# Two-layer decoder: cross attention scores as half-depth row groups, identity products in front of TensorE's waits, and a new order of the work

## The edit

1. In a2 the scores of one part are no longer two products with 128 rows of depth and 308 columns, but four with 64 rows (two heads) and 154 columns: rows 0 to 63 write the first bank of the pair and rows 64 to 127 the second, in turn. The eight heads of a part lie in another order in the banks, and `values()` picks them accordingly. xa keeps its full depth.
2. `room()` can put identity products into the bank that a part has just been given, before the part's own wait for data. A block multiplies the 128x128 identity with itself (128 columns), up to four blocks go in one instruction, and the part's own products overwrite them. FILLERS lists 53 parts with 161 blocks in all. So that they stand ahead of the wait, every part now takes its bank first and waits for its data behind that.
3. All numbers of PLAN and LEAN are new, so the order on each engine and the banks change throughout. GpSimd waits for its last product of the linear attention before it spreads the keys of xa.

```diff
--- before.py
+++ after.py
@@ -47,82 +47,96 @@
...
-    "a2_norm.pe": 0.4, "a2_out.dve": 1.67, "a2_out.pe": 3.4, "a2_out.pool": 0.74, "a2_q.act": 0.27,
...
+    "a1.d.dve": 0.63, "a1.e.act": 0.91, "a1.g.0.pool": 1.6, "a1.g.1.pool": 1.84, "a1.g.2.pool": 0.68,
...
+    "a1_out.pe": 2.39, "a1_out.pool": 1.19, "a1_q.act": 0.49, "a1_q.pe": 1.56, "a1_v.act": 1.11,
...
+FILLERS = {
+    (0, 0, ('mix_norm', 0)): 4, (0, 0, ('mixed', 0)): 2, (0, 0, ('a1_norm', 0)): 13, (0, 0, ('shift', 1)): 1, (0, 0, ('a1_norm', 1)): 2,
+    (0, 0, ('a1_hid', 0, 0)): 1, (0, 0, ('ffn_norm', 0)): 4, (0, 0, ('a2_norm', 1)): 2, (0, 0, ('xa_norm', 0)): 6, (0, 0, ('xa_q', 0)): 8,
+    (0, 0, ('xa', 's', 0, 0)): 2, (0, 0, ('xa', 't', 0, 0)): 1, (0, 0, ('xa', 't', 0, 1)): 2, (0, 0, ('xa', 's', 1, 0)): 2,
+    (0, 1, ('mix_norm', 0)): 3, (0, 1, ('mixed', 0)): 2, (0, 1, ('in_norm', 1)): 4, (0, 1, ('a1', 's', 0, 0)): 1, (0, 1, ('a2_norm', 0)): 3,
+    (0, 1, ('a2_h_norm', 0)): 3, (0, 1, ('ffn_hid', 0, 0)): 3, (0, 1, ('a2_norm', 1)): 3, (0, 1, ('a2', 't', 1, 1)): 1, (0, 1, ('ffn', 1)): 1,
+    (0, 1, ('gla', 'g', 0)): 1, (0, 1, ('xa_norm', 0)): 3, (0, 1, ('xa', 's', 1, 0)): 3, (1, 0, ('mixed', 0)): 2, (1, 0, ('in_norm', 1)): 6,
+    (1, 0, ('mix_norm', 1)): 1, (1, 0, ('a2_norm', 0)): 3, (1, 0, ('a2_h_norm', 0)): 3, (1, 0, ('ffn_hid', 0, 0)): 3, (1, 0, ('a2_norm', 1)): 3,
+    (1, 0, ('a2', 't', 1, 1)): 1, (1, 0, ('ffn', 1)): 1, (1, 0, ('gla', 'g', 0)): 1, (1, 0, ('xa_norm', 0)): 3, (1, 0, ('xa', 's', 1, 0)): 3,
+    (1, 1, ('mix_norm', 0)): 2, (1, 1, ('a1_norm', 0)): 13, (1, 1, ('a1_norm', 1)): 2, (1, 1, ('a1_hid', 0, 0)): 1, (1, 1, ('a2_norm', 0)): 2,
+    (1, 1, ('ffn_norm', 0)): 4, (1, 1, ('a2_norm', 1)): 2, (1, 1, ('xa_norm', 0)): 6, (1, 1, ('xa_q', 0)): 8, (1, 1, ('xa', 's', 0, 0)): 2,
+    (1, 1, ('xa', 't', 0, 0)): 1, (1, 1, ('xa', 't', 0, 1)): 2, (1, 1, ('xa', 's', 1, 0)): 2, (1, 1, ('moe_out', 1)): 3,
 }
...
@@ -764,29 +778,38 @@
 
             def rooms(b, it):
 
-                def room(*key):
+                def room(*key, part=None):
+
                     name, _, before = SLOTS[(b, it) + key]
                     for other, n in before:
                         pe.wait_ge(sem("free_" + other), n)
-                    return slot(name), (sem("full_" + name), 1)
+                    ps = slot(name)
+                    n = FILLERS.get((b, it, part), 0)
+                    while n > 0:
+                        k = min(n, 4)
+                        out = ps[:, 0:k * P] if name.startswith("one") else ps[:, 0, 0:k * P]
+                        mm(out.rearrange("p (k t) -> p k t", k=k), ident[:, :], bc(ident[:, :], k), start=True, stop=True)
+                        n -= k
+                    return ps, (sem("full_" + name), 1)
                 return room
 
             def whole(b, it):
                 side, room = Side(b, it), rooms(b, it)
                 at, by, emptied = side.at, side.by, side.emptied
 
-                need("w_a1")
-                for h in both:
-                    pe.wait_ge(*emptied("T", LN_A1, h))
                 for key, fm in (("q", fm1), ("k", fm2)):
                     for j in range(2):
-                        ps, full = room(key + "_a1", j)
+                        ps, full = room(key + "_a1", j, part=("a1_" + key, j))
+                        if key == "q" and j == 0:
+                            need("w_a1")
+                            for h in both:
+                                pe.wait_ge(*emptied("T", LN_A1, h))
                         for n in range(2):
                             m = mm(cut(ps[:, n, :]), fl({"q": wq, "k": wk}[key]["a1"])[:, tok(2 * j + n)], fm[b], start=True, stop=True)
                         m.then_inc(*full)
...
@@ -923,26 +948,29 @@
                 at, by, emptied = side.at, side.by, side.emptied
                 mine = [(n, 2 * h + n) for n in range(2)]
 
-                def turn(ln):
-
+                def turn(ln, tag):
+
+                    ps, full = room("T", ln, h, part=(tag, h))
                     pe.wait_ge(*at("normed", ln, h))
-                    ps, full = room("T", ln, h)
                     for n, i in mine:
                         m = pe.transpose(ps[:, tok(n)], normed_h[b][h][:, n, :], ident[:, :])
                     m.then_inc(*full)
 
...
                     x_out = []
 
                     def scores(n):
                         i, hf = 2 * h + n // 2, n % 2
-                        ps, full = room("XS", t, h, n)
-                        for k in range(2):
-                            f = 2 * hf + k
-                            m = mm(ps[:, k, 0:HG * CK], wide_q[b][:, 0 if t == "xa" else f, tok(i)], xk_wide[b][:, f].rearrange("p h t -> p (h t)"), start=True, stop=True)
+                        ps, full = room("XS", t, h, n, part=(t, "s", h, n))
+                        if n == 0:
+                            if t == "xa":
+                                pe.wait_ge(*emptied("q_xa", h))
+                            else:
+                                for j in range(2):
+                                    pe.wait_ge(*emptied("q_a2", h, j))
+                            pe.wait_ge(*at("keys_spread", t))
+                        if t == "xa":
+                            for k in range(2):
+                                f = 2 * hf + k
+                                m = mm(ps[:, k, 0:HG * CK], wide_q[b][:, 0, tok(i)], xk_wide[b][:, f].rearrange("p h t -> p (h t)"), start=True, stop=True)
+                        else:
+
+                            for e in range(2):
+                                f = 2 * hf + e
+                                for k in range(2):
+                                    r = slice(2 * DH * k, 2 * DH * k + 2 * DH)
+                                    m = mm(ps[:, k, 2 * CK * e:2 * CK * e + 2 * CK], wide_q[b][r, f, tok(i)], xk_wide[b][r, f, 2 * k:2 * k + 2].rearrange("p h t -> p (h t)"), start=True, stop=True)
                         m.then_inc(*full)
 
                     def turns(n):
+                        ps, full = room("XT", t, h, n, part=(t, "t", h, n))
                         pe.wait_ge(*at("xprobs", t, h, n))
-                        ps, full = room("XT", t, h, n)
                         for k in range(8):
                             m = pe.transpose(ps[0:CK, k // 4, (k % 4) * P:(k % 4 + 1) * P], xp(b, h, n)[:, k, :], ident[:, :])
                         m.then_inc(*full)
 
                     def values(n):
                         hf = n % 2
+                        if hf == 0:
+                            x_out[:] = room("XO", t, h, n // 2, part=(t, "v", h, n))
                         pe.wait_ge(*emptied("XT", t, h, n))
                         if n == 0:
                             if t == "xa":
                                 pe.wait_ge(*at("xv_biased"))
                             else:
                                 pe.wait_ge(*emptied("CK", "a2"))
-                        if hf == 0:
-                            x_out[:] = room("XO", t, h, n // 2)
                         ps, full = x_out
-                        for k in range(8):
-                            f, g = 2 * hf + k // 4, k % 4
+                        for q in range(2 * HG):
+                            e, g = divmod(q, HG)
+                            f = 2 * hf + e
                             hd = HG * f + g
+                            k = HG * e + g if t == "xa" else HG * (g // 2) + 2 * e + g % 2
                             m = mm(ps[DH * g:DH * g + DH, tok(f)], xv[t][b][:, DH * hd:DH * hd + DH],
                                    xpT(b, h)[:, k, :], start=True, stop=True, tile_position=(0, DH * g))
                         if hf:
...
-                    if t == "xa":
-                        pe.wait_ge(*emptied("q_xa", h))
-                    else:
-                        for j in range(2):
-                            pe.wait_ge(*emptied("q_a2", h, j))
-                    pe.wait_ge(*at("keys_spread", t))
                     yield t, "gate", h
...
@@ -1947,6 +1977,7 @@
                             pool.wait_ge(*at("gathered", s - 2))
                         G.tensor_tensor(qs_ring(b, s)[:, n, :], st_ring(b, s)[:, n, :], q_fm[b], ALU.mult).then_inc(*by("q_applied", s, n))
                         yield "gla", "q", s, n
+                pool.wait_ge(*at("q_applied", G_PAIRS - 1, 1))
                 spread_keys("xa")
                 yield "keys_xa"
```

More of the change, by code:

```diff
@@ L83 @@
-    "xa.x.act": 0.88, "xa_norm.act": 0.17, "xa_norm.dve": 0.34, "xa_norm.pe": 0.08, "xa_out.dve": 0.64,
-    "xa_out.pe": 1.08, "xa_out.pool": 0.24, "xa_q.act": 0.48, "xa_q.pe": 0.79, "y_a1.pool": 0.9,
-    "y_a2.pool": 0.24, "y_b1.pool": 0.69, "y_b2.pool": 2.67, "y_xa.pool": 1.26,
[13 rows of a table added]
+    "ck_xa.pe": 0.43, "ck_xa.pool": 1.52, "ctx_norm.act": 0.43, "ctx_norm.dve": 0.27, "ctx_norm.pe": 0.09,
+    "ctx_stats.dve": 0.4, "ctx_stats.pool": 0.54, "ffn.dve": 2.33, "ffn.pe": 0.66, "ffn.pool": 0.27,
```

(147 more changed lines are left out.)

62 lines of the change are left out of this document (7 added, 55 removed), and 49 rows, old and new, of tables (LEAN, PLAN).

## The computation

```python
x = x + rwkv_like_mix(ln(x))                        # shift, key and value products, scan over tokens
x = x + xattn(ln(x), ctx)                           # a1 and a2 below, 16 heads of 32 features
x = x + quantized_ffn(ln(x))
x = x + gated_linear_attention(ln(x))               # 16 heads of 8
x = x + cross_attention(ln(x), ctx)                 # "xa", 16 heads of 8 features
x = x + mixture_of_experts(ln(x))                   # 8 experts, top 2

def _mha(x, y, wq, wk, wv, ...):                    # a1: y = x, 512 keys; a2: y = context, 77 keys
    q, k, v = per_head(_ln(x), wq), per_head(_ln(y), wk), per_head(_ln(y), wv)
    a = softmax(einsum('bhsd,bhtd->bhst', q, k) * D ** (-0.5))
    o = einsum('bhst,bhtd->bhsd', a, v)
    x_out = x + o @ li1_w + li1_b
    return x_out + gelu(_ln(x_out) @ li2_w + li2_b) @ li3_w + li3_b
```

## Baseline

| | |
|---|---|
| median of 3 runs | 947.87 us (945.84 to 950.16) |
| the profiled execution, its own time | 944.86 us |
| span of the profile | 943.1 us, mean granted TensorE clock 0.962 |
| TensorE busy | 825.2 us (87%), weight loads 543.0 us (58%) |
| VectorE busy | 717.5 us (76%) |
| ScalarE busy | 575.4 us (61%) |
| GpSimd busy | 439.3 us (47%) |

### One profiled run, no edit

The page is one execution under the profiler, slowest core; times in us unless marked ns, Lnnn a source line. Parts: engine busy times, 40 slices in busy tenths (PEclk is TensorE's granted clock), DMA queues, the critical chain, the costliest instruction groups (busy, mean ns, idle before and its releaser), DMA issues.

```text
span 943.1 us, 17002 instructions
## 1 busy us (share of the span) xinstructions
PE 825.2 (87%) x6194; PEld 543.0 (58%) x6194; DVE 717.5 (76%) x1704; ACT 575.4 (61%) x1180; POOL 439.3 (47%) x453
## 2 busy tenths in 40 slices
PE   1699997999999978789987999898999998877998
PEld 0445564655877732467863445565677774335776
DVE  3877876987787589787778788678878757979763
ACT  0348866886657553456643879596855756444672
POOL 4346554764553225553333566456655420555420
PEclk9889998999999999899986999998999999999998
DMA  7610000000000000000000000000000000000000
GB/s 102 145 34 1 1 2 1 2 1 2 1 1 1 1 1 0 1 1 1 7 18 0 1 2 1 1 2 1 2 2 1 1 1 1 0 1 1 2 7 17
DMA packets 30733, 8.69 MB, mean 9 GB/s; under 512 B 20451, under 2 KB 30267, under 8 KB 30651
## 3 DMA queue, kind: packets, MB, share of 16 engines
q1 hardware_dynamic: 25904, 7.23, 3.7%
q10 hardware_dynamic: 4747, 0.37, 0.4%
HBM read 6.55 MB, written 1.05 MB: 8 GB/s over the span
## 4 chain that ended last, share of the span: by engine, by line
PE 50%; DVE 29%; ACT 9%; issue 7%; POOL 4%; SPq 1%; DMA 0%; DVEq 0%; POOLq 0%; ACTq 0%
PE psum L800 7%; PE psum L808 6%; PE psum L951 5%; PE psum L970 4%; DVE nmax L1524 4%; PE psum L939 4%; ACT room_p L1270 4%; DVE scratch L1704 3%; DVE sm L1699 3%; PE psum L977 3%; PE psum L821 3%; DVE wide_k L1621 2%; DVE stat L1651 2%; DVE sm L1708 2%; PE psum L785 2%
## 5 line engine op out<-in xcount | busy, mean ns | idle before, releaser
L1920 POOL TENSOR_TENSOR room_p<-room_p,rrec 128x1024 f32<-128x1024 f32 (+3 forms) x128 | 159.4, 1253 | 101.8 <-DVE rrec L1528 101.3
L1270 ACT ACTIVATE room_p<-psum,nmax 128x512 f32<-128x512 f32 x256 | 173.4, 705 | 14.5 <-DVE nmax L1524 14.3
L1524 DVE TENSOR_REDUCE nmax<-psum 128x2 f32<-128x1024 f32 x128 | 153.9, 1209 | 25.5 <-PE psum L800 25.5
L1961 POOL TENSOR_TENSOR rstd<-var_eps,minus_half 128x2 f32<-128x2 f32 x96 | 67.5, 703 | 179.4 <-DVE var_eps L1662 166.5
L1979 POOL TENSOR_TENSOR scratch<-scratch,sm 128x616 f32<-128x616 f32 x64 | 78.1, 1229 | 104.2 <-DVE sm L1710 104.2
L800 PE MATMUL psum<-wide_k,wide_q 32*128 32x512 f32 x512 | 106.8, 644 | 16.2 <-DVE scratch L1540 8.1
L808 PEld LDWEIGHTS psum<-ident,room_p 128*128 128x128 f32 x640 | 70.3, 143 | 47.1 <-issue 30.8
L808 PE MATMUL psum<-ident,room_p 128*128 128x128 f32 x640 | 86.4, 282 | 2.8 <-DVE room_p L1540 2.6
L970 PE MATMUL psum<-wide_k,wide_q 128*128 128x308 f32 x256 | 80.2, 445 | 4.6 <-ACT wide_q L1466 2.2
L1400 ACT ACTIVATE wide_v<-psum 77x1024 f32<-77x1024 f32 x64 | 64.0, 1012 | 28.8 <-PE psum L977 28.6
L977 PE MATMUL psum<-ident,scratch 128*77 128x128 f32 x512 | 68.1, 277 | 8.0 <-POOL scratch L1979 5.0
(11 more groups left out here) (259 smaller groups left out, 1686.9 us busy)
## 6 DMA issues: line engine op xcount, KB each, us to landing
x_in<-in_x_dram SPq DMA_DIRECT2D x8, 128.0 KB, 2.3
li_a<-in_L_xattn_a_li_w_dram SPq DMA_DIRECT2D x4, 256.0 KB, 4.4
out_dram<-x SPq DMA_DIRECT2D x8, 128.0 KB, 1.8
wq_a<-in_L_xattn_a_wq_dram SPq DMA_DIRECT2D x2, 256.0 KB, 3.6
wo_a<-in_L_xattn_a_li_w_dram SPq DMA_DIRECT2D x2, 256.0 KB, 4.0
wide_o<-in_L_ffn_w_dram SPq DMA_DIRECT2D x2, 256.0 KB, 4.1
moe_w<-in_L_ffn_w_dram SPq DMA_DIRECT2D x2, 256.0 KB
wk_a<-in_L_xattn_a_wk_dram SPq DMA_DIRECT2D x1, 256.0 KB, 4.9
```

The costliest lines, as they stand in the source:

```text
L1270: ins = A(p_ring[:, n % P_RING, g, :], ps[:, k, :], ACT.Exp, bias=nmax[b][:, n % 2, g:g + 1], accum_out=rsum[b][:, n % 2, g:g + 1])
L1524: V.tensor_reduce(nmax[b][:, n % 2, 2 * p:2 * p + 2], ps, AX_X, ALU.max, negate=True).then_inc(*by("row_max", n, p))
L1920: G.tensor_tensor(part_p, part_p, last(rrec[b][:, n % 2, 2 * p:2 * p + 2], T - (n % NT) * P), ALU.mult).then_inc(*by("p_scaled", n, p))
L1961: return G.tensor_tensor(dst, src, minus_half[0:src.shape[0], :].to_broadcast([src.shape[0], n]), ALU.pow).then_inc(*by(*tell))
```

## On the chip

The edit cost 13.8% of the run time.

The changed kernel takes 1079.64 us (median, 1077.19 to 1080.39) against 948.68 us (median of four, measured beside it): the ratio is 1.138, with a 95% interval of 1.135 to 1.141. It is 131 us slower, where 20 us faster was forecast.

The account below looks back on a forecast made before the run. The prediction took TensorE to bound most of the kernel (50% of the chain of waits, VectorE 29%). From 947.9 us: 10 off for row groups, 9 for clock, 3 added for block delay, 4 off for order: 928 us, range 912 to 940.

Parts of the forecast that it names:

- The new order follows the shorter scores: 4 us more.: Order of all engine queues: new tables fitted to the shorter scores were to win 4 us.
- strongest way to be wrong: New order stalls TensorE, identity blocks delay late data: 28 us lost against 23 won, 953 us; slower had chance 0.06.
- The clock term, 9 us won: TensorE's granted clock: identity blocks fill idle gaps before the dips and win back 9 us.
- 13 us of known dips: Clock falls to 0.79 in 46:69 and 0.78 and 0.85 in 483:529, after idle TensorE, losing 13 us.
- The identity blocks, 6 us won net: 161 blocks before TensorE's waits, 42 us of work mostly in idle time: 9 us won from clock, 3 lost by delay.
- The row groups, 10 us won: First cross attention's scores on TensorE: half-depth products cut about 40 us to 20; 10 us of that shortens the kernel.
- allowance for overhead: First cross attention's scores: 256 records of 154 columns take about 16 us at the self-attention's rate, 20 with overhead.
- I count half: Score line: only half its work stood on the chain of waits, so 20 us less TensorE work gives 10 us.

## Looking back

### Why the prediction was wrong

The kernel became 13.8% slower (1079.64 us against 948.68), where 928 us was forecast. The prediction summed three terms: 10 us won by half-depth row groups in the first cross attention's scores, 6 us net by identity products in front of waits (9 won from the clock, 3 lost by delay), and 4 us by the new order.

**The main cause is the new order of the queues, which lets the two sequences slip apart.** With only the new tables PLAN and LEAN (and one added wait on GpSimd that comes with them) the kernel before took 1077.72 us, a ratio of 1.1325, the loss but for half a per cent. With all the change but the old tables it took 960.31 us. The tables are not bad in every stage: with one of the 355 numbers put back (the planned ScalarE time of the linear attention's softplus, from 0.84 to 1.99) the changed kernel took 959.5 us, 120 us less. The queues of the two are the same up to a planned 329 us, early in the first sequence's linear attention. From there on, with the new number, VectorE's queue has the second half of the second sequence's feed-forward block behind the first sequence's linear attention. The two halves leave the block 18.8 us apart instead of 2.4, and the linear attention, which needs both, starts 53 us behind the first sequence's instead of 31 (20 in the kernel before). The lag grows to 121 us in the second pass. There each engine, which runs its parts in the fixed order, meets stretches with little to do: from 850 to 875 us VectorE works 8.9 of 25 us and ScalarE 6.0.

Shown is that the order is the cause, and that a single number decides it. That it works through the lag is what the traces of all eight kernels agree with: lags of 20 us at 949 to 960 us, of 31 at 960, of 53 in the first pass and 117 to 121 in the second at 1078 to 1082. And in the second pass the stretch from the first sequence's linear attention to the end grew from 165 to 262 us, by 97 us, while the lag grew by 101. Still, an edit that moved only the slipped parts of the queue was not made, and the kernel with the one number put back also lets the second sequence lead the second pass. So how much of the 120 us belongs to the slip in the first pass, and how much to the other lead in the second, stays open.

**The step that failed: "The new order follows the shorter scores: 4 us more."** It measured 128 us on the other side (1077.72 against 950.12 of the kernel before, measured beside it). The prediction gave the order a sign and a small size with no row behind either. It named the order's danger, as its strongest way to be wrong, at 953 us and gave slower a chance of 0.06; that price was taken from the identity blocks' 42 us of work, while a new order had no such bound. Before the result, the kernel itself held the numbers and the function that turns them into queues, and what it makes of them could have been read: two self-attentions that had been neighbours in the second pass (626.1 and 626.2 us, end of one and start of the next) are planned 81 us apart (634.6 and 715.3), and the planned end goes from 1012.3 to 1097.3 us. That is not the new durations alone: if the parts of both sets of queues are given the old durations, the ends are 1012 and 1103 us. With the one number put back the plan ends at 1016.6.

**The clock term, 9 us won.** The forecast looked at the clock as something that 13 us of known dips would give back. It took the dip from 46 to 69 us to follow the idle first 23 us, but in the 23 us between the two TensorE was busy for 14.67 us, at a clock of 0.84. The order moved the clock by far more. With the new order alone, the same 6194 matmul records were busy for 885.8 us, with the old order for 825.2, at mean granted clocks of 0.907 and 0.962. In the changed kernel the clock is low in stretches in which the queues leave TensorE waiting: 0.72 from 825 to 850 us, where it was busy 14.2 of 25 us, and 1.00 from 625 to 650, where it was busy 21.7. A mean below 1.00 says that a part of the stretch ran at 1.2 GHz and not at 2.4. Of the 131 us by which the span grew under the order alone, 61 are matmul time and 71 idle time.

**The identity blocks, 6 us won net.** In the changed kernel, taking all 161 blocks out changed nothing that is clear of the intervals (1081.65 us without, 1079.64 with). Their work was sized rightly, 51 us measured where 42 was estimated, and they did lift the clock, from 0.893 to 0.912, worth 21 us of full-speed time. But this did not come off the end. In the old order, for which they weren't listed, they cost 9 us (960.31 against 951.07, both with the row groups), and with the one number put back they changed the time by too little to be seen (959.5 with, 960.17 without), though the clock again rose, from 0.940 to 0.950.

**The row groups, 10 us won.** That they shorten the scores was right: alone, in the old order, they took the scores of both cross attentions on TensorE from 80.2 to 65.0 us, 15 us where 20 was forecast. A 154-column record cost 93 ns, not the 63 that were scaled from the self-attention's 512-column records, nor the 78 that the forecast had with its allowance for overhead. The Trainium skill, TensorEngine Tiling (Array Packing), section Theoretical Speedup, states a speedup of up to twofold for a depth of 64 or less. The traces have 39.5 against 23.8 us for the first cross attention, 1.7-fold, which agrees. But the kernel's time did not move: ratio 0.9993 (0.9965 to 1.002). The step "I count half" failed too. It took a line's share of the chain of waits for what a shorter line gives back. VectorE's wait for these scores fell by only 4.8 us, from 30.7 to 25.9, and TensorE's busy time did not fall in all (828.0 against 825.2 us) at a lower mean clock (0.945 against 0.962). Most of that difference in clock is one execution's scatter: the medians of 10 and 19 executions are 0.949 and 0.954, 5 us more withheld. Why it is lower at all stays open. The same page of the Trainium skill, section PSUM Bottleneck, warns that tiling speeds up TensorE but not the emptying of its banks. Here VectorE's 51.2 us of subtractions and 50 us of each reduction were indeed as long as before.

### What to carry to other kernels

A table that decides the order of fixed queues can be the largest part of a change, however small the code beside it. Build the queues, see how far the sequences that should overlap run apart at each stage and when the plan ends, and price that before any matmul: here the kernel's own plan had the loss, 85 us longer by its count where 131 was measured. Test how the order answers to one number; where a single number moves 1080 us by 120, the order stands next to a choice that can fall either way. And count a gain on one engine only where the next engine's wait for it is seen to end with it: 15 us of shorter matmuls shortened that wait by 5 us, and the kernel by nothing that could be seen.

### What the runs showed of the hardware

Identity products put in front of TensorE's waits raised its granted clock, and that alone did not bring time. The 51 us of them lifted the mean clock from 0.893 to 0.912 in one order and from 0.945 to 0.959 in another, and in neither do the clocks of the executions with and without them overlap. The kernels took 2 us less (within the intervals) and 9 us more. And with an identical list of matmuls the order alone moved TensorE's busy time by 61 us, from 825.2 to 885.8, as the mean clock went from 0.962 to 0.907. So its busy time can't be read as an amount of work without the clock beside it.
